# Last stage of a fused transformer kernel: block maxima and inverses of two pairs in a PSUM bank, two results earlier, TensorE by pairs

## The chip, the cores and the metric

The kernel runs on one core of a Trainium2 chip. Times are device microseconds of one execution. TensorE does the matrix products, VectorE (DVE) and ScalarE (ACT) the elementwise work, GpSimd (POOL) more elementwise work, and SyncE (SP) issues the transfers. SBUF is the working memory, PSUM the eight banks into which TensorE writes; a bank holds 512 fp32 numbers in each of 128 partitions.

## The reference, cut to what matters

Four layers follow each other on x, 1024 tokens (4 x 256) of 512 numbers: a cross attention with 32 heads, a mixture of 64 expert biases, a second cross attention, and a linear layer whose operands are rounded to a 4-bit format. Each adds tanh(gate) times its output to x, and reads a layer norm of x. The change touches the last layer alone:

```python
def quantize_mxfp4(t):
    tb = t.reshape(shp[:-1] + (shp[-1] // 32, 32))
    amax = jnp.max(jnp.abs(tb), axis=-1, keepdims=True)
    shared_exp = jnp.floor(jnp.log2(safe_amax)) - 2
    scale = jnp.exp2(shared_exp)
    v = tb / scale
    e = jnp.clip(jnp.floor(jnp.log2(jnp.maximum(jnp.abs(v), 2.0 ** -10))), 0.0, 2.0)
    step = jnp.exp2(e - 1.0)
    q = jnp.clip(jnp.round(jnp.abs(v) / step) * step, 0.0, 6.0) * jnp.sign(v)
    return (q * scale).reshape(shp)
...
out = jnp.einsum('bsk,nk->bsn', quantize_mxfp4(x), quantize_mxfp4(weight)) + bias
...
x = x + jnp.tanh(g_ffn[1]) * ffn(layernorm(x), weight, bias)
```

So each row of 512 is cut into 16 blocks of 32; the largest magnitude of a block gives a power of two, and each number is rounded to one of eight magnitudes times that power.

## The kernel before, in words

Every engine has a program of its own, written out by hand in order; engines wait for each other through counting semaphores (`wait_ge`), and an instruction that must see the output of the one before it on VectorE waits through `link`. Nothing reorders the instructions of an engine.

The 1024 tokens are 8 tiles of 128 rows (`xs[:, t, :]`). The second attention runs over slots; its last slots are written `at(g, s, GROUPS, 0)` to `(GROUPS, 2)`, and there the work of the last layer is put in between on each engine. The last layer takes the tiles in 4 pairs (`PAIRS`), tiles 2p and 2p + 1 in pair p. For a pair:

- `pair_stats` (VectorE) and `pair_rstd` (GpSimd, L1572 and L1574) make mean and inverse deviation; `pair_centred` (ScalarE, L1582) writes x minus mean, or rather its negative, to `qv`.
- `pair_units` (VectorE) finds the maxima of the 32 blocks of the pair (L1590), scales them (L1593, one instruction per tile), cuts the exponent out of them (L1596, L1597), makes the factor for the way back (L1599) and multiplies the pair by the inverse (L1603, one per tile). The three small arrays are `am[:, p, 0..2, :]` in SBUF, 32 numbers per partition.
- `pair_steps` (VectorE) clamps the pair (L1610) and makes the rounding constant in `qa` (L1612, L1613).
- The rounding itself is one addition, one subtraction and one multiplication that writes bf16 to `xqb`. For pairs 0 and 1 (`POOL_PAIRS = 2`) GpSimd does it (`pair_rounded_pool`, L1618, L1620, L1622), for pairs 2 and 3 VectorE (`pair_rounded`, L1627, L1628, L1630).
- `ffn_transpose` (TensorE, L1676) transposes a tile's 4 blocks of 128 columns into `t_bank[i % 2]`, `ffn_copy` (ScalarE, L1683) copies them to `xqT`, and `product` (TensorE, L1690 x4 and L1691 for the bias) writes to `ffn_bank[t % 6]`.
- `result` (VectorE, L1657) adds tanh(gate) times the bank to `xs`, and SP writes the tile out (L1977).

The order on GpSimd is: rounding of pair 0, variance of pair 2, rounding of pair 1, variance of pair 3. On ScalarE the copy of tile 0, then `pair_centred` of pair 3, then the copies of tiles 1 to 7. On VectorE, after pair 1's `pair_steps` and the last two accumulations of the attention (L1355, L1359), pairs 2 and 3 follow in full, and then the eight results:

```python
for p in range(POOL_PAIRS, PAIRS):
    pair_units(dve, p)
    pair_steps(dve, p)
    pair_rounded(dve, p)
for t in range(TILES):
    result(t)
```

On TensorE the transposes of tile t + 1 stand ahead of product t. The six banks of `ffn_bank` are the attention's; `o_bank[0]` takes the attention's last output (L1355 reads it), `o_bank[1]` is free from the last transpose of the weights on.

Of the kernel before, what the change touches and what calls it, by code (L numbers as in the profile page):

```python
# [8 lines left out]
U32 = mybir.dt.uint32  # L9
ALU = mybir.AluOpType  # L10
# [9 lines left out]
TILES = BATCH * SEQ // P  # L20
# [6 lines left out]
EXP_MASK = 0x7F800000  # L27
# [4 lines left out]
def build(nc, x, ctx_in, mask, g_xattn, g_ffn, wq, wo, wkv, qn, kn, rw, rb, eb, fw, fb, out):  # L32
    with ExitStack() as ctx:
# [3 lines left out]
        def sem(name):  # L37
            return ctx.enter_context(nc.semaphore(name))


        def bank(name):
            return ctx.enter_context(nc.psum_tensor(name, [P, 512], F32))

        s_bank = [bank(f"s_bank{i}") for i in range(2)]
        t_bank = [bank(f"t_bank{i}") for i in range(2)]
        o_bank = [bank(f"o_bank{i}") for i in range(2)]
        q_bank = bank("q_bank")
        d_bank = bank("d_bank")
# [6 lines left out]
        with ExitStack() as over_xT:  # L55
            def sbx(name, shape, dt=F32):
                return over_xT.enter_context(nc.sbuf_tensor(name, shape, dt))
            am = sbx("am", [P, TILES // 2, 3, 2 * DM // QBLK])
# [112 lines left out]
        def wait(eng, s, v, cap=None):  # L171

            if isinstance(v, int):
                v = v if cap is None else min(v, cap)
                if v <= 0:
                    return
            eng.wait_ge(s, v)
# [1203 lines left out]
        def link(dve, ins):  # L1381

            steps["chain"] += 1
            ins.then_inc(chain, 1)
            dve.wait_ge(chain, steps["chain"])
# [145 lines left out]
        POOL_PAIRS = 2  # L1531

        NBLK = DM // QBLK
# [12 lines left out]
        fq_copied = sem("fq_copied")  # L1546
        ffn_mm = sem("ffn_mm")
        ffn_done = sem("ffn_done")
        ffn_bank = [s_bank[0], s_bank[1], o_bank[1], q_bank, d_bank, o_bank[0]]

        def quant_bank(i):

# [2 lines left out]
        def blocks(ap):  # L1555
            return ap.rearrange("p t (b k) -> p (t b) k", k=QBLK)
# [5 lines left out]
        def pair_stats(dve, p):  # L1562

            dve.wait_ge(st_ready, TILES + 2 * p + 2)
            for t in range(2 * p, 2 * p + 2):
                ins = dve.bn_aggr(mv[:, t, :], st6[:, t, :])
            ins.then_inc(pvar_ready, 1)
# [8 lines left out]
        def pair_centred(act, p):  # L1576
# [5 lines left out]
                ins = act.activation(qv[:, p, i, :], xs[:, t, :], ACT.Identity, bias=mv[:, t, 0:1], scale=-1.0)  # L1582
            ins.then_inc(centred, 1)

        def pair_units(dve, p):

            largest, twice, inverse = [am[:, p, j, :] for j in range(3)]
            v = qv[:, p, :, :]
            dve.wait_ge(centred, p + 1)
            link(dve, dve.tensor_reduce(largest, blocks(v), AX.X, ALU.max, apply_absolute_value=True))  # L1590
            dve.wait_ge(prstd_ready, p + 1)
            for i in range(2):
                ins = dve.tensor_scalar(largest[:, i * NBLK:(i + 1) * NBLK], largest[:, i * NBLK:(i + 1) * NBLK],  # L1593
                                        rstd[:, 2 * p + i:2 * p + i + 1], LEAST, ALU.mult, ALU.max)
            link(dve, ins)
            dve.tensor_scalar(twice.bitcast(U32), largest.bitcast(U32), EXP_MASK, None, ALU.bitwise_and)  # L1596
            link(dve, dve.tensor_scalar(inverse.bitcast(U32), largest.bitcast(U32), EXP_MASK, EXP_MASK,  # L1597
                                        ALU.bitwise_and, ALU.bitwise_xor))
            dve.tensor_scalar(twice, twice, -0.5, None, ALU.mult)  # L1599
            for i in range(2):  # L1600
                row = v[:, i, :].rearrange("p (b k) -> p b k", k=QBLK)
                unit = inverse[:, i * NBLK:(i + 1) * NBLK].unsqueeze(2).to_broadcast([P, NBLK, QBLK])
                ins = dve.scalar_tensor_tensor(out=row, in0=row, scalar=rstd[:, 2 * p + i:2 * p + i + 1], in1=unit,  # L1603
                                               op0=ALU.mult, op1=ALU.mult)
            link(dve, ins)

        def pair_steps(dve, p):

            v, a = qv[:, p, :, :], qa[:, p % 2, :, :]
            link(dve, dve.tensor_scalar(v, v, 3.0, -3.0, ALU.min, ALU.max))  # L1610
            wait(dve, fq_pool, p - 1)
            link(dve, dve.tensor_scalar(a.bitcast(U32), v.bitcast(U32), EXP_MASK, None, ALU.bitwise_and))  # L1612
            dve.tensor_scalar(a, a, 0.5, ROUND, ALU.max, ALU.mult).then_inc(r_ready, 1)  # L1613
# [10 lines left out]
        def pair_rounded(dve, p):  # L1624
            v, a = qv[:, p, :, :], qa[:, p % 2, :, :]
            dve.wait_ge(r_ready, p + 1)
            link(dve, dve.tensor_tensor(v, v, a, ALU.add))  # L1627
            link(dve, dve.tensor_tensor(v, v, a, ALU.subtract))  # L1628
            dve.wait_ge(fq_mm, 2 * (p - 1))
            dve.tensor_tensor(blocks(xqb[:, p % 2, :, :]), blocks(v), wide(1, p), ALU.mult).then_inc(fq_dve, 1)  # L1630
# [23 lines left out]
        def ffn_dve(dve):  # L1654
            def result(t):
                dve.wait_ge(ffn_mm, t + 1)
                dve.scalar_tensor_tensor(out=xs[:, t, :], in0=ffn_bank[t % 6][:, :], scalar=tgf[:, 1:2],  # L1657
                                         in1=xs[:, t, :], op0=ALU.mult, op1=ALU.add).then_inc(ffn_done, 1)

            pair_stats(dve, 3)  # L1660
            for p in range(POOL_PAIRS, PAIRS):
                pair_units(dve, p)
                pair_steps(dve, p)
                pair_rounded(dve, p)
            for t in range(TILES):
                result(t)

        def ffn_transpose(pe, i):
            p = i // 2
            if p < POOL_PAIRS:  # L1670
                pe.wait_ge(fq_pool, p + 1)
            else:
                pe.wait_ge(fq_dve, p - POOL_PAIRS + 1)
            wait(pe, fq_copied, i - 1)
            for c in range(NC):
                mm = pe.transpose(quant_bank(i)[:, c * P:(c + 1) * P], xqb[:, i // 2 % 2, i % 2, c * P:(c + 1) * P],  # L1676
                                  identb[:, :])
            mm.then_inc(fq_mm, 1)
# [6 lines left out]
        def ffn_pe(pe):  # L1685
            def product(t):
                pe.wait_ge(fq_copied, t + 1)
                wait(pe, ffn_done, t - 5)
                for c in range(NC):
                    pe.matmul(ffn_bank[t % 6][:, :], xqT[:, t % 2, c, :], wfT[:, c, :], start=c == 0, stop=False)  # L1690
                pe.matmul(ffn_bank[t % 6][:, :], ones_b[:, :], fb_rows[:, :], start=False, stop=True).then_inc(ffn_mm, 1)  # L1691
            pe.wait_ge(fb_ready, 4)
            pe.wait_ge(w_copied, WT)
            for t in range(TILES):
                ffn_transpose(pe, t)
                if t == 4:
                    pe.wait_ge(layers[1].d_acc, UNITS)
                if t >= 1:
                    product(t - 1)
            product(TILES - 1)  # L1700

        def ffn_act(act):
            ffn_copy(act, 0)
# [366 lines left out]
```

## Time and profile before

| | us |
|---|---|
| median of 3 runs | 1421.86 (1421.54 to 1423.15) |
| the profiled execution's own time | 1423.81 |
| its span in the profile | 1422.0 |
| busy: TensorE, VectorE, ScalarE, GpSimd | 1344.5, 967.6, 862.3, 867.4 |

The span is what the profile shows of one execution, from its first to its last instruction; around it lie 1.8 us that no row shows. Busy times are sums over the whole span, so they say little of the last 45 us, which the change touches; there the timelines are to be read. A row with x2 is two instructions put together, its length from the start of the first to the end of the last.

### The profile page before, as it was taken

To read this page: it belongs to the slowest core of one execution; us is meant where nothing else is said; L and a number is where in the kernel's file an instruction comes from. 1 tells how busy PE (TensorE), PEld (TensorE's weight loads), DVE (VectorE), ACT (ScalarE), POOL (GpSimd) and SP (SyncE) were. 2 spreads that over 40 slices of the span, in tenths; PEclk is the share of its full clock that TensorE was granted. 3 is DMA by queue.
4 is the path that set the end of the run, shared out by engine and by line. 5 is a ranking of instruction groups with operands and counts; after the bars stand their busy time and mean duration, and the time that the engine had idled before them with its cause. 6 is when DMAs were issued, how large, how long until landed. Compare 5 with 4: busy or idle time off the path is not lost.

```text
span 1422.0 us, 26109 instructions
## 1 busy us (share of the span) xinstructions
PE 1344.5 (95%) x7592; PEld 1147.4 (81%) x7592; DVE 967.6 (68%) x2402; ACT 862.3 (61%) x2250; POOL 867.4 (61%) x1061
## 2 busy tenths in 40 slices
PE   6899999999999999999999989899999999999864
PEld 5788888888888888888888777677888888888742
DVE  6455656565656665665665666679778777777998
ACT  3565565665565566656665653576777777777641
POOL 7575575575575674764764554367766766667552
PEclk9999999999999999999999998899999999999975
DMA  3010010010010100100110010111211111111001
GB/s 128 9 60 16 1 60 16 9 50 15 22 43 9 37 30 7 37 30 7 39 35 15 24 47 8 38 45 46 75 37 37 52 45 52 52 39 43 8 1 59
DMA packets 27877, 49.01 MB, mean 34 GB/s; under 512 B 4145, under 2 KB 4401, under 8 KB 27826
## 3 DMA queue, kind: packets, MB, share of 16 engines
q1 hardware_dynamic: 27826, 48.38, 10.7%
q8 instruction: 25, 0.41, 0.1%
q14 instruction: 26, 0.21, 0.0%
HBM read 46.27 MB, written 2.10 MB: 34 GB/s over the span
## 4 chain that ended last, share of the span: by engine, by line
PE 80%; DVE 11%; ACT 3%; POOL 3%; issue 2%; DMA 0%; DVEq 0%; SPq 0%; ACTq 0%; POOLq 0%
PE q_bank L302 9%; PE q_bank L304 9%; PE q_bank L303 9%; PE d_bank L304 7%; PE d_bank L302 6%; PE d_bank L303 6%; PE o_bank L302 4%; PE o_bank L304 3%; PE o_bank L303 3%; PE t_bank L531 3%; PE s_bank L1066 3%; PE s_bank L302 3%; PE s_bank L303 2%; PE s_bank L304 2%; PE o_bank L343 2%
## 5 line engine op out<-in xcount | busy, mean ns | idle before, releaser
L471 POOL TENSOR_TENSOR probs<-probs,rs 128x512 f32<-128x512 f32 x128 | 133.8, 1045 | 198.4 <-DVE rs L804 198.3
L689 ACT ACTIVATE probs<-s_bank,nb,rq 128x320 f32<-128x320 f32 x256 | 156.8, 620 | 157.3 <-DVE nb L795 157.2
L302 PE MATMUL q_bank<-xT_lo,wq_hi 128*128 128x512 f32 x480 | 194.9, 406 | 5.6 <-DVE vc_lo L905 3.9
L304 PE MATMUL q_bank<-xT_hi,wq_hi 128*128 128x512 f32 x480 | 189.3, 394 | 0.0
L303 PE MATMUL q_bank<-xT_hi,wq_lo 128*128 128x512 f32 x480 | 188.8, 393 | 0.0
L318 POOL TENSOR_TENSOR rq<-rq_var,mhalf 128x8 f32<-128x8 f32 x64 | 105.7, 1652 | 86.6 <-DVE rq_var L351 86.6
L326 POOL TENSOR_TENSOR sq<-sq 128x512 f32<-128x512 f32 x64 | 82.6, 1291 | 118.4 <-ACT sq L334 118.4
L844 DVE TENSOR_TENSOR qT_lo<-q_bank,qT_hi 128x512 fp32r<-128x512 f32 x60 | 41.5, 692 | 165.9 <-ACT sq L334 165.9
L334 ACT ACTIVATE sq<-q_bank 64x512 f32<-64x512 f32 x240 | 142.4, 593 | 9.1 <-PE t_bank L343 6.0
L791 DVE TENSOR_REDUCE nmx<-s_bank 128x1 f32<-128x320 f32 x256 | 113.1, 482 | 2.6 <-PE s_bank L304 0.6
L302 PEld LDWEIGHTS q_bank<-xT_lo,wq_hi 128*128 128x128 f32 x480 | 90.4, 188 | 28.5 <-DVE vc_lo L905 6.1
L304 PEld LDWEIGHTS q_bank<-xT_hi,wq_hi 128*128 128x128 f32 x480 | 90.1, 188 | 21.1
L303 PEld LDWEIGHTS q_bank<-xT_hi,wq_lo 128*128 128x128 f32 x480 | 90.6, 189 | 18.4
L302 PE MATMUL d_bank<-wo_lo,oT_hi 128*128 128x512 f32 x252 | 99.8, 396 | 0.4 <-POOL wo_lo L433 0.3
L701 ACT CAST pT_hi<-t_bank 128x512 fp32r<-128x512 f32 x128 | 69.0, 592 | 51.4 <-PE t_bank L531 51.3
L304 PE MATMUL d_bank<-wo_hi,oT_hi 128*128 128x512 f32 x252 | 99.5, 395 | 0.0
L303 PE MATMUL d_bank<-wo_hi,oT_lo 128*128 128x512 f32 x252 | 99.2, 394 | 0.0
L1332 DVE TENSOR_TENSOR vw_lo<-o_bank,vw_hi 64x512 fp32r<-64x512 f32 x128 | 87.7, 685 | 4.3 <-ACT vw_hi L1238 2.6
L302 PE MATMUL s_bank<-kT_lo,qT_hi 128*128 128x320 f32 x256 | 86.9, 340 | 1.2 <-DVE qT_lo L844 1.2
L814 DVE TENSOR_TENSOR pT_lo<-t_bank,pT_hi 128x512 fp32r<-128x512 f32 x128 | 82.3, 684 | 1.4 <-ACT pT_hi L701 1.4
L1243 ACT CAST qT_hi<-q_bank 128x512 fp32r<-128x512 f32 x60 | 35.2, 587 | 77.8 <-PE q_bank L304 77.8
L1238 ACT CAST vw_hi<-o_bank 64x512 fp32r<-64x512 f32 x128 | 74.5, 582 | 8.7 <-PE o_bank L304 7.8
(362 smaller groups left out, 4231.5 us busy)
## 6 DMA issues: line engine op xcount, KB each, us to landing
raw_a<-in_wq SPq DMA_DIRECT2D x64, 256.0 KB, 2.6
raw_a<-in_wkv SPq DMA_DIRECT2D x32, 256.0 KB, 2.7
raw_o<-in_wo SPq DMA_DIRECT2D x32, 256.0 KB, 2.7
raw_o<-in_wo SPq DMA_DIRECT2D x8, 512.0 KB, 4.0
raw_a<-in_wo SPq DMA_DIRECT2D x8, 512.0 KB, 3.5
xs<-in_x SPq DMA_DIRECT2D x8, 256.0 KB, 4.9
out<-xs SPq DMA_DIRECT2D x8, 256.0 KB, 2.1
fwv<-in_fw SPq DMA_DIRECT2D x4, 256.0 KB, 2.4
```

Source lines behind the costliest of these rows:

```text
L302: pe.matmul(dst, lhs[0], rhs[1], start=start, stop=False)
L303: pe.matmul(dst, lhs[1], rhs[0], start=False, stop=False)
L304: return pe.matmul(dst, lhs[0], rhs[0], start=False, stop=stop)
L318: pool.tensor_tensor(rq[:, head:head + 2, half * 4:half * 4 + 4], rq_var[:, :, :].rearrange("p t h -> p h t"), mhalf[:, :].rearrange("p (h ...
L326: pool.tensor_tensor(sq[:, 0, :], sq[:, 0, :], sq[:, 1, :], ALU.add).then_inc(L.sq_sum, 1)
L334: ins = act.activation(sq[pos * 64:pos * 64 + 64, r, :], query_bank(g, s)[r * 64:r * 64 + 64, :], ACT.Square)
L471: pool.tensor_tensor(p2[:, :, 0:256], p2[:, :, 0:256], r2.to_broadcast([P, 2, 256]), ALU.mult)\
L689: act.activation(probs[:, par, j, 0:320], s_bank[j % 2][:, 0:320], ACT.Exp, bias=nb[:, par, j:j + 1], scale=rq[:, head, tile:tile + 1], ac ...
L791: dve.tensor_reduce(nmx[:, par, j:j + 1], s_bank[j % 2][:, 0:320], AX.X, ALU.max, negate=True)\
L814: dve.tensor_tensor(pT[1][:, j, :], bank[:, :], pT[0][:, j, :].bitcast(F32), ALU.subtract)\
L1238: ins = act.copy(hi, o_bank[0][rows, :])
L1332: ins = dve.tensor_tensor(lo, o_bank[0][rows, :], hi.bitcast(F32), ALU.subtract)
```

## The change

`pair_blocks` chooses where the three small arrays of a pair lie. For pairs 1 and 2 (`BESIDE_POOL`) they are three pieces of 32 numbers in `o_bank[1]`, 96 for each pair; the factor for the way back is still written to `am[:, p, 1, :]`, which the rounding reads. For pairs 0 and 3 they stay in `am`. Tiles 2 and 5 swap their banks, so that `o_bank[1]` takes a product only at tile 5. Results 0 and 1 move on VectorE from the end to between `pair_units` and `pair_steps` of pair 2. TensorE transposes two tiles and then makes both products; the wait for the attention's accumulations stands ahead of product 2 instead of product 3.

```diff
--- before.py
+++ after.py
@@ -1546,7 +1546,8 @@
         fq_copied = sem("fq_copied")
         ffn_mm = sem("ffn_mm")
         ffn_done = sem("ffn_done")
-        ffn_bank = [s_bank[0], s_bank[1], o_bank[1], q_bank, d_bank, o_bank[0]]
+        ffn_bank = [s_bank[0], s_bank[1], o_bank[0], q_bank, d_bank, o_bank[1]]
+        BESIDE_POOL = range(1, POOL_PAIRS + 1)
 
         def quant_bank(i):
 
@@ -1582,9 +1583,16 @@
                 ins = act.activation(qv[:, p, i, :], xs[:, t, :], ACT.Identity, bias=mv[:, t, 0:1], scale=-1.0)
             ins.then_inc(centred, 1)
 
+        def pair_blocks(p):
+
+            if p in BESIDE_POOL:
+                at = (p - 1) * 3 * 2 * NBLK
+                return [o_bank[1][:, at + j * 2 * NBLK:at + (j + 1) * 2 * NBLK] for j in range(3)]
+            return [am[:, p, j, :] for j in (0, 2, 1)]
+
         def pair_units(dve, p):
 
-            largest, twice, inverse = [am[:, p, j, :] for j in range(3)]
+            largest, inverse, power = pair_blocks(p)
             v = qv[:, p, :, :]
             dve.wait_ge(centred, p + 1)
             link(dve, dve.tensor_reduce(largest, blocks(v), AX.X, ALU.max, apply_absolute_value=True))
@@ -1593,10 +1601,10 @@
                 ins = dve.tensor_scalar(largest[:, i * NBLK:(i + 1) * NBLK], largest[:, i * NBLK:(i + 1) * NBLK],
                                         rstd[:, 2 * p + i:2 * p + i + 1], LEAST, ALU.mult, ALU.max)
             link(dve, ins)
-            dve.tensor_scalar(twice.bitcast(U32), largest.bitcast(U32), EXP_MASK, None, ALU.bitwise_and)
+            dve.tensor_scalar(power.bitcast(U32), largest.bitcast(U32), EXP_MASK, None, ALU.bitwise_and)
             link(dve, dve.tensor_scalar(inverse.bitcast(U32), largest.bitcast(U32), EXP_MASK, EXP_MASK,
                                         ALU.bitwise_and, ALU.bitwise_xor))
-            dve.tensor_scalar(twice, twice, -0.5, None, ALU.mult)
+            dve.tensor_scalar(am[:, p, 1, :], power, -0.5, None, ALU.mult)
             for i in range(2):
                 row = v[:, i, :].rearrange("p (b k) -> p b k", k=QBLK)
                 unit = inverse[:, i * NBLK:(i + 1) * NBLK].unsqueeze(2).to_broadcast([P, NBLK, QBLK])
@@ -1660,9 +1668,12 @@
             pair_stats(dve, 3)
             for p in range(POOL_PAIRS, PAIRS):
                 pair_units(dve, p)
+                if p == POOL_PAIRS:
+                    result(0)
+                    result(1)
                 pair_steps(dve, p)
                 pair_rounded(dve, p)
-            for t in range(TILES):
+            for t in range(2, TILES):
                 result(t)
 
         def ffn_transpose(pe, i):
@@ -1691,13 +1702,13 @@
                 pe.matmul(ffn_bank[t % 6][:, :], ones_b[:, :], fb_rows[:, :], start=False, stop=True).then_inc(ffn_mm, 1)
             pe.wait_ge(fb_ready, 4)
             pe.wait_ge(w_copied, WT)
-            for t in range(TILES):
+            for t in range(0, TILES, 2):
                 ffn_transpose(pe, t)
-                if t == 4:
+                ffn_transpose(pe, t + 1)
+                if t == 2:
                     pe.wait_ge(layers[1].d_acc, UNITS)
-                if t >= 1:
-                    product(t - 1)
-            product(TILES - 1)
+                product(t)
+                product(t + 1)
 
         def ffn_act(act):
             ffn_copy(act, 0)
```

On VectorE, pair 2 reads as follows before. `am` are the small arrays in SBUF, `qv` the pair, `qa` the rounding constants.

```order
L1590 TENSOR_REDUCE am<-qv 128x32
L1593 TENSOR_SCALAR am<-am,rstd 128x16 x2
L1596 TENSOR_SCALAR am<-am 128x32
L1597 TENSOR_SCALAR am<-am 128x32
L1599 TENSOR_SCALAR am<-am 128x32
L1603 SCALAR_TENSOR_TENSOR qv<-qv,rstd,am 128x512 x2
L1610 TENSOR_SCALAR qv<-qv 128x1024
L1612 TENSOR_SCALAR qa<-qv 128x1024
L1613 TENSOR_SCALAR qa<-qa 128x1024
```

The same place on VectorE in the changed kernel, where `o_bank` is the PSUM bank and L1665 is the line of `result`:

```order
L1598 TENSOR_REDUCE o_bank<-qv 128x32
L1601 TENSOR_SCALAR o_bank<-o_bank,rstd 128x16 x2
L1604 TENSOR_SCALAR o_bank<-o_bank 128x32
L1605 TENSOR_SCALAR o_bank<-o_bank 128x32
L1607 TENSOR_SCALAR am<-o_bank 128x32
L1611 SCALAR_TENSOR_TENSOR qv<-qv,rstd,o_bank 128x512 x2
L1665 SCALAR_TENSOR_TENSOR xs<-s_bank,tgf,xs 128x512 x2
L1618 TENSOR_SCALAR qv<-qv 128x1024
L1620 TENSOR_SCALAR qa<-qv 128x1024
L1621 TENSOR_SCALAR qa<-qa 128x1024
```

The small steps name the bank instead of `am`, and two results have come in ahead of the clamp (L1610, now L1618); pair 1 changes in the same way, without the results. On TensorE the last tiles read as follows before; L1676 are transposes, L1690 and L1691 a product.

```order
L1676 MATMUL t_bank<-identb,xqb 128x128 x4
L1690 MATMUL o_bank<-wfT,xqT 128x512 x4
L1691 MATMUL o_bank<-fb_rows,ones_b 128x512
L1676 MATMUL t_bank<-identb,xqb 128x128 x4
L1690 MATMUL s_bank<-wfT,xqT 128x512 x4
L1691 MATMUL s_bank<-fb_rows,ones_b 128x512
L1690 MATMUL s_bank<-wfT,xqT 128x512 x4
L1691 MATMUL s_bank<-fb_rows,ones_b 128x512
```

The last tiles on TensorE in the changed kernel, from product 4 on:

```order
L1701 MATMUL d_bank<-wfT,xqT 128x512 x4
L1702 MATMUL d_bank<-fb_rows,ones_b 128x512
L1701 MATMUL o_bank<-wfT,xqT 128x512 x4
L1702 MATMUL o_bank<-fb_rows,ones_b 128x512
L1687 MATMUL t_bank<-identb,xqb 128x128 x8
L1701 MATMUL s_bank<-wfT,xqT 128x512 x4
L1702 MATMUL s_bank<-fb_rows,ones_b 128x512
L1701 MATMUL s_bank<-wfT,xqT 128x512 x4
L1702 MATMUL s_bank<-fb_rows,ones_b 128x512
```

Product 5 (into `o_bank`) has moved from between the transposes of tiles 6 and 7 to ahead of both; the same holds for products 1 and 3 and the pairs behind them.

## Rows read from the trace of the kernel before

**Rows 1.** The page of the profiled execution, its first line.

```profile
span 1422.0 us, 26109 instructions
```

**Rows 2.** Chain that ended last, from 1376 us: start, length in us, engine, tile, line.

```profile
1379.23 1.90 DVE am L1593 x2
...
1381.15 1.82 DVE am L1596
```

**Rows 3.** Timeline of VectorE, pair 1: start, us, engine, line, operation, out<-in, shapes.

```profile
1378.01 1.19 DVE L1590 TENSOR_REDUCE am<-qv 128x32 f32<-128x1024 f32 x1
1379.23 1.89 DVE L1593 TENSOR_SCALAR am<-am,rstd 128x16 f32<-128x16 f32 x2
1381.15 1.82 DVE L1596 TENSOR_SCALAR am<-am 128x32 uint32<-128x32 uint32 x1
...
1383.19 1.41 DVE L1603 SCALAR_TENSOR_TENSOR qv<-qv,rstd,am 128x512 f32<-128x512 f32 x2
1384.63 0.75 DVE L1355 SCALAR_TENSOR_TENSOR xs<-q_bank,tgx,xs 128x512 f32<-128x512 f32 x1
...
1386.03 0.68 DVE L1610 TENSOR_SCALAR qv<-qv 128x1024 f32<-128x1024 f32 x1
...
1387.47 0.69 DVE L1613 TENSOR_SCALAR qa<-qa 128x1024 f32<-128x1024 f32 x1
```

**Rows 4.** Timeline of GpSimd, 1378 to 1396 us.

```profile
1378.58 2.37 POOL L1620 TENSOR_TENSOR qv<-qv,qa 128x1024 f32<-128x1024 f32 x1
1381.03 1.91 POOL L1622 TENSOR_TENSOR xqb<-qv,am 128x1024 bf16<-128x1024 f32 x1
1382.91 0.23 POOL L1572 TENSOR_SCALAR mv<-mv 128x2 f32<-128x2 f32 x1
1383.23 1.28 POOL L1574 TENSOR_TENSOR rstd<-mv,mhalf 128x2 f32<-128x2 f32 x1
...
1393.09 1.91 POOL L1622 TENSOR_TENSOR xqb<-qv,am 128x1024 bf16<-128x1024 f32 x1
```

**Rows 5.** Timeline of VectorE, pair 2.

```profile
1389.75 1.19 DVE L1590 TENSOR_REDUCE am<-qv 128x32 f32<-128x1024 f32 x1
1390.97 2.21 DVE L1593 TENSOR_SCALAR am<-am,rstd 128x16 f32<-128x16 f32 x2
...
1396.69 0.69 DVE L1610 TENSOR_SCALAR qv<-qv 128x1024 f32<-128x1024 f32 x1
```

**Rows 6.** Timeline of VectorE, pair 3.

```profile
1402.54 1.21 DVE L1590 TENSOR_REDUCE am<-qv 128x32 f32<-128x1024 f32 x1
...
1406.02 0.69 DVE L1610 TENSOR_SCALAR qv<-qv 128x1024 f32<-128x1024 f32 x1
```

**Rows 7.** Timeline of TensorE, last tiles.

```profile
1412.01 0.61 PE L1676 MATMUL t_bank<-identb,xqb 128*128 128x128 bf16 x4 [4.11 <-DVE xqb L1630]
...
1414.97 1.91 PE L1690 MATMUL s_bank<-wfT,xqT 128*128 128x512 bf16 x4
1416.67 0.63 PE L1691 MATMUL s_bank<-fb_rows,ones_b 65*128 65x512 bf16 x1
```

**Rows 8.** Timeline of VectorE, the last result.

```profile
1418.80 0.75 DVE L1657 SCALAR_TENSOR_TENSOR xs<-s_bank,tgf,xs 128x512 f32<-128x512 f32 x1 [0.70 <-PE s_bank L1691]
```

**Rows 9.** Lines 351 and 795: ns min/median/max, first and last start; timelines near 611.

```profile
L351 DVE TENSOR_SCALAR rq_var<-o_bank x32: 155/156/168, 39.9 to 815.4; 128x8 f32<-128x8 f32 x32
...
L795 DVE TENSOR_TENSOR nb<-nmx,rq x128: 160/161/1057, 48.6 to 849.3; 128x2 f32<-128x2 f32 x128
...
611.21 0.16 DVE L351 TENSOR_SCALAR rq_var<-o_bank 128x8 f32<-128x8 f32 x1
...
610.37 1.04 POOL L471 TENSOR_TENSOR probs<-probs,rs 128x512 f32<-128x512 f32 x1 [1.28 <-DVE rs L804]
```

**Rows 10.** Timeline of ScalarE.

```profile
1389.87 1.33 ACT L1582 ACTIVATE qv<-xs,mv 128x512 f32<-128x512 f32 x2 [5.77 <-DVE mv L1566]
...
1412.65 0.59 ACT L1683 COPY xqT<-t_bank 128x512 bf16<-128x512 bf16 x1 [6.19 <-PE t_bank L1676]
```

## The prediction

> **What bounds the kernel now.** I read the span and the engines' shares first, then the chain that ended last over the stretch that the diff touches, then the timelines of VectorE and GpSimd side by side, last those of ScalarE and TensorE. The span is 1422.0 us [rows 1]. The diff touches only the last 45 us, and there VectorE sets the end: the chain goes through its instructions one after another from 1378 to 1412, and two of its pieces are out of proportion. L1593 and L1596 work on 16 and 32 numbers per partition, yet they hold the chain for 1.90 and 1.82 us [rows 2]. The two timelines say why. In pair 1 L1593 comes up at 1379.23 and is done at 1381.12 [rows 3]; GpSimd's L1620 ends at 1378.58 + 2.37 = 1380.95, and L1622 begins at 1381.03 [rows 4]. L1596 comes up at 1381.15 and ends at 1382.97 [rows 3], L1622 at 1381.03 + 1.91 = 1382.94 [rows 4]. So each waits for the GpSimd instruction then in work. Pair 2 repeats it, with 2.21 us for L1593 [rows 5] beside GpSimd's second rounding [rows 4]. Pair 3, with GpSimd idle, needs 1402.54 to 1406.02 = 3.48 us from the block maxima (L1590) to the clamp (L1610) [rows 6]; pair 1 needs 1378.01 to 1384.63 = 6.62 for the same instructions [rows 3], pair 2 1389.75 to 1396.69 = 6.94 [rows 5]. The holds cost 3.14 and 3.46 us of chain. After VectorE's last product operand TensorE sets the end: from its transposes at 1412.01 [rows 7] to the last result at 1418.80 [rows 8] are 6.79 us.
>
> **Do PSUM operands escape the hold?** The diff puts maxima, power and inverse of pairs 1 and 2 into a PSUM bank. The nearest row is L351, a small TENSOR_SCALAR that reads PSUM: 32 instances between 155 and 168 ns, and the one at 611.21 lies inside GpSimd's L471, 610.37 to 611.41; L795, as small but with two SBUF inputs, has a median of 161 ns and a maximum of 1057 [rows 9]. So held instructions exist in this trace, and the form with PSUM is not among them. I take no hold. What is not shown is the same instruction with its output in PSUM too, and SCALAR_TENSOR_TENSOR (L1603) with the inverse from PSUM. Per-instruction extra cost: none by L351 (156 ns, where SBUF forms take 161). I take 0 and keep up to 0.05 us on each of pair 1's eight instructions for the range; in pair 2 some slack hides it (below).
>
> The Trainium skill, page "SBUF — State Buffer", section "Who interferes with whom", says that an instruction of VectorE with at most one SBUF input and outside the two-port modes does not contend with GpSimd, while a two-port one is blocked for the whole of a GpSimd instruction that came first. By that rule the small steps go free, which L351's maximum of 168 ns supports; but it speaks against the change at the clamp (L1610), which stays SBUF to SBUF and would now meet GpSimd's next two instructions; what that makes of the sum is rival B.
>
> **The sum, step by step.** (1) Pair 1's block maxima start at 1378.01 as before. With 3.48 us they end at 1381.49. Between there and the clamp stand an accumulation and its statistics, 1384.63 to 1386.03 = 1.40 [rows 3], so the clamp comes up at 1382.89. GpSimd's L1622 ends at 1382.94: the clamp loses 0.05. Clamp, mask and rounding constant take 1386.03 to 1387.47 + 0.69 = 1388.16, 2.13 us [rows 3]. New end 1385.07, 3.09 earlier.
>
> (2) GpSimd rounds pair 1 as soon as that is done. It ended at 1393.09 + 1.91 = 1395.00 [rows 4], 6.84 after 1388.16; now 1391.91.
>
> (3) VectorE meanwhile: 1388.16 to 1389.75 = 1.59 [rows 3, 5] to pair 2's maxima, which start at 1386.66 and take 3.48: 1390.14. Then come results 0 and 1, which the change puts here. A result costs 0.75 [rows 8]: result 0 ends at 1390.89. Result 1 needs product 1, and this is the one new wait. ScalarE centres pair 3 0.12 after pair 2's maxima begin, for 1.33 us [rows 5, 10], 1386.78 to 1388.11; its copy of tile 1 stands behind that and costs 0.59 [rows 10], 1388.70; TensorE, which now has product 1 right behind product 0 and no longer behind the transposes of pair 1, needs 2.33 us (1414.97 to 1416.67 + 0.63) [rows 7]: 1391.08. Result 1 ends at 1391.83. Pair 2's clamp is queued behind it, and so is all the rest of VectorE's work; but until 1391.91 the clamp would be held by GpSimd's L1622 in any case. The two results, 1.5 us of work, thus lie in a hold, and 0.08 us is the slack. The clamp starts at 1391.91 instead of 1396.69 [rows 5]: 4.78 earlier.
>
> (4) Behind both roundings GpSimd does the variance and the power of the next pair, L1572 and L1574. They now stand beside the wide steps that go from SBUF to SBUF with one input. Lower bound of the loss 0: at 1383.19 L1603 ran beside them at 1.41 for two [rows 3] while L1574 took 1.28 [rows 4]. Upper bound: to the end of L1574, 1383.23 + 1.28 = 1384.51, which is 1.57 behind 1382.94 [rows 4]. The row that is nearest, L1603, shows no loss, but has another form; I take 0.35 at each of the two places, 0.70.
>
> (5) From the clamp of pair 2 to the transposes of pair 3, 1396.69 to 1412.01 = 15.32 us [rows 5, 7], VectorE works alone, in SBUF as before: kept. Tiles 2 to 5 have all their TensorE and ScalarE work hidden under it.
>
> (6) The tail. Before, TensorE put product 5 between the transposes of tiles 6 and 7. Now eight transposes come first, ScalarE's copy of tile 6 starts 0.64 after the first (1412.65 against 1412.01) and takes 0.59 [rows 7, 10], product 6 starts 1.28 after the first transpose. Four matmuls take 1416.67 - 1414.97 = 1.70 [rows 7], so five 2.13: product 7 starts at 3.41 and is done 2.33 later, at 5.74; result 7 at 5.79 instead of 6.79. Gain 1.00. In the old run the last product went faster, 1.50 from the end of product 6 (1417.30) to result 7 [rows 7, 8]; if the same came back here, the gain would be 1.6; lower bound 0.9. Results 2 to 5, at most 3.0 us, fit ahead of result 6 at 3.66. The output transfers behind result 7 are kept.
>
> The two swapped banks and the earlier wait for the accumulations cost nothing: the last accumulation now ends near 1385.9 and product 2 can't start before 1392; without that cover a late product 2 would still delay only tile 2's result, after 1407.
>
> Sum: 4.78 - 0.70 + 1.00 = 5.08 us. The profiled execution took 1423.81 (span 1422.0) and would come out at 1418.7; the median of the runs is 1421.86, so I forecast 1416.8.
>
> The Trainium skill, page "VectorE: DVE Perf Modes", section on the TRN2 errata, gives an instruction from PSUM a fixed term of 120 cycles against 58 from SBUF. An estimate from that page at its 0.96 GHz is 0.065 us more for each of pair 1's eight instructions, 0.5 us, and the sum would be 1417.3; the 156 ns of L351 [rows 9] do not show such a term, so I leave it out.
>
> **Rivals.** *A, the hold stays.* If the form with output or second input in PSUM still needs what GpSimd holds, L1603 for instance, pair 1's first multiplication waits to 1380.95 and its second to 1382.94, ending near 1383.65, a gain of 0.95. In pair 2 the same, and the results come on top: 0.55 earlier in all. With the tail 1.55: 1420.3. Should every step be held, pair 2 would lose about what the tail gains: 1421.9. For it: no row has these exact operands. Against it: L351.
>
> *B, GpSimd's pair of small instructions holds the clamp in full,* 1.57 at both places: 4.78 - 3.14 + 1.00 = 2.64, so 1419.2.
>
> *C, product 1 is late.* If something keeps it behind GpSimd's rounding as before, where it could only follow the transposes of pair 1, it would end about 2.8 us after 1391.91, and the clamp would start at 1395.5: 1.2 + 1.0 gives 1419.7. Against it stands the new order on TensorE. It costs one for one from 1391.16 on.
>
> *D, slower than before: PSUM is dear for small VectorE instructions.* Eight in pair 1 and eight in pair 2 follow each other through semaphores. With c us more on each, the chain loses 16 c less the 0.08 of slack, against a gain of 5.08: from c = 0.32 the change gains nothing; at c = 0.55 the time is 1425.5. For it: no row shows write and read back through PSUM in a chain. Against it: 156 ns for a whole instruction.
>
> **How the numbers follow.** A change of this kernel can be told from none at about 0.2%, 2.8 us. The forecast's own range goes from 1415.4 (no loss in (4), tail 1.6) to 1418.2 (0.85 lost at each place, 0.4 in PSUM, tail 0.9). I give it 0.82, B 0.07, A 0.05, C 0.03, D 0.03. The range from 1415.3 to 1419.3 takes in B and leaves out 0.11 besides the forecast's misses. Faster by more than 0.2%: the forecast, 0.82. Within: A, B and C, 0.15. Slower: D, 0.03.
>
> **What the profile would show.** Right: in pairs 1 and 2 the steps after the maxima at 0.2 us each while GpSimd rounds; no VectorE row of 1.8 us left; result 0 and 1 near 1390 to 1392; pair 2's clamp near 1392.3, right behind GpSimd's L1622; last result about 5.8 us after the transposes of tile 6. Wrong: L1603's successor above 1 us (A), the clamp of either pair at 1.5 us or more (B), VectorE idle ahead of result 1 (C), small PSUM steps at 0.4 us or more (D). The forecast fails most easily at (4), where the wide steps meet GpSimd's small ones.

## The result, and the profile after

| | before | changed |
|---|---|---|
| median us, 19 runs each | 1421.54 (1415.92 to 1425.14) | 1413.92 (1408.49 to 1420.84) |
| ratio, 95% interval | | 0.9952 (0.9939 to 0.9966) |
| profiled execution, its span | 1423.81, 1422.0 | 1418.74, 1416.9 |
| stage: start of pair 1's maxima to start of the last result | 1378.01 to 1418.80 = 40.79 | 1378.85 to 1413.75 = 34.90 |

The change makes the kernel faster by 0.48%, 6.8 us, with an interval from 4.8 to 8.7 (this is the ratio, taken over all runs; the two medians happen to lie 7.6 us apart). The forecast was 5.1 us faster, 1416.8, with a range from 1415.3 to 1419.3; the median lies 1.4 us under the range, so the forecast of the time was wrong, while "faster by more than 0.2%" came true. The stage, which is the part that differs, became 5.89 us shorter in the trace. Since the start of the stage moves between executions, all places below are counted from it.

VectorE's timeline in the changed kernel, pairs 1 and 2 and the last result (L1598 is the old L1590, L1601 the old L1593, L1604 the old L1596, L1618 the clamp, L1665 a result):

```profile
1378.85 1.20 DVE L1598 TENSOR_REDUCE o_bank<-qv 128x32 f32<-128x1024 f32 x1
1380.09 0.39 DVE L1601 TENSOR_SCALAR o_bank<-o_bank,rstd 128x16 f32<-128x16 f32 x2
1380.51 0.20 DVE L1604 TENSOR_SCALAR o_bank<-o_bank 128x32 uint32<-128x32 uint32 x1
...
1382.38 0.75 DVE L1355 SCALAR_TENSOR_TENSOR xs<-q_bank,tgx,xs 128x512 f32<-128x512 f32 x1
...
1383.78 0.73 DVE L1618 TENSOR_SCALAR qv<-qv 128x1024 f32<-128x1024 f32 x1
...
1385.27 0.69 DVE L1621 TENSOR_SCALAR qa<-qa 128x1024 f32<-128x1024 f32 x1
...
1387.55 1.19 DVE L1598 TENSOR_REDUCE o_bank<-qv 128x32 f32<-128x1024 f32 x1
...
1391.07 1.41 DVE L1665 SCALAR_TENSOR_TENSOR xs<-s_bank,tgf,xs 128x512 f32<-128x512 f32 x2
1392.40 0.96 DVE L1618 TENSOR_SCALAR qv<-qv 128x1024 f32<-128x1024 f32 x1
...
1413.75 0.75 DVE L1665 SCALAR_TENSOR_TENSOR xs<-s_bank,tgf,xs 128x512 f32<-128x512 f32 x1 [1.38 <-PE s_bank L1702]
```

This answers [rows 3], [rows 5] and [rows 8]. The scalings that stood for 1.89 us take 0.39, the exponent cut that stood for 1.82 takes 0.20. Pair 1 needs 1378.85 to 1382.38 = 3.53 us from maxima to the accumulation, pair 2 1387.55 to 1391.07 = 3.52. No small step waits any more, and none is dearer than in SBUF by more than 0.02 us. The clamp of pair 2 is 0.96 long instead of 0.69.

GpSimd's timeline in the changed kernel (L1628 and L1630 are the old L1620 and L1622, L1573 and L1575 the old L1572 and L1574):

```profile
1379.39 2.39 POOL L1628 TENSOR_TENSOR qv<-qv,qa 128x1024 f32<-128x1024 f32 x1
1381.87 1.91 POOL L1630 TENSOR_TENSOR xqb<-qv,am 128x1024 bf16<-128x1024 f32 x1
1383.74 0.22 POOL L1573 TENSOR_SCALAR mv<-mv 128x2 f32<-128x2 f32 x1
1384.05 1.23 POOL L1575 TENSOR_TENSOR rstd<-mv,mhalf 128x2 f32<-128x2 f32 x1
...
1390.89 1.91 POOL L1630 TENSOR_TENSOR xqb<-qv,am 128x1024 bf16<-128x1024 f32 x1
1392.78 0.66 POOL L1573 TENSOR_SCALAR mv<-mv 128x2 f32<-128x2 f32 x1
1393.52 1.33 POOL L1575 TENSOR_TENSOR rstd<-mv,mhalf 128x2 f32<-128x2 f32 x1
```

This answers [rows 4]. The roundings take what they took, 2.39 and 1.91, although VectorE now works beside them. The clamp of pair 2 comes up at 1392.40 and is held until L1630 ends at 1390.89 + 1.91 = 1392.80. Then the clamp goes first: the small L1573 lasts 0.66 instead of 0.23, so it is GpSimd that waits. At pair 1 L1573 is 0.04 us ahead of the clamp (1383.74 against 1383.78) and takes its usual 0.22; the clamp lasts 0.73 instead of 0.68. L1575, which follows at both places beside VectorE's wide steps, takes 1.23 and 1.33.

TensorE's timeline in the changed kernel, the last two tiles:

```profile
1407.98 1.03 PE L1687 MATMUL t_bank<-identb,xqb 128*128 128x128 bf16 x8 [5.92 <-DVE xqb L1638]
1409.66 1.49 PE L1701 MATMUL s_bank<-wfT,xqT 128*128 128x512 bf16 x3 [0.65 <-DVE xs L1665]
1410.94 0.63 PE L1702 MATMUL s_bank<-fb_rows,ones_b 65*128 65x512 bf16 x1
1411.37 1.91 PE L1701 MATMUL s_bank<-wfT,xqT 128*128 128x512 bf16 x4
1413.08 0.63 PE L1702 MATMUL s_bank<-fb_rows,ones_b 65*128 65x512 bf16 x1
```

This answers [rows 7]. From the eight transposes to the last result (1413.75) are 5.77 us. The matmuls of both products stand 0.43 us apart (product 6 shows three of its four, one record is missing), and the granted clock of this stretch is the lower level, 1.2 GHz:

```profile
1402.20:1407.90 5.70, 0.00 (x0) 0.00 (x0) 5.53 (x7) 0.00 (x0) 0.00 (x0) 0.91 0.00 0
1408.00:1413.70 5.70, 5.05 (x17) 2.08 (x18) 3.31 (x5) 1.07 (x2) 0.00 (x0) 0.50 0.58 215
```

The first row is the wait for VectorE's last operand: no matmul in it, clock 0.91. The second is the tail, clock 0.50. (Columns: stretch, its length, busy time and instructions of TensorE's matmuls and weight loads, VectorE, ScalarE, GpSimd, granted clock, DMA share, GB/s.)

### The profile page after: what moved, and what is told of

It reads as the page before. It is cut to its first block, busy times and chain, and to the rows that moved or that the text cites. A ratio compares the mean times of both kernels' runs of the same rounds, so it can differ in the third digit from the quotient of the medians.

```text
span 1416.9 us, 26108 instructions
## 1 busy us (share of the span) xinstructions
PE 1343.6 (95%) x7590; PEld 1148.6 (81%) x7592; DVE 961.2 (68%) x2402; ACT 861.1 (61%) x2250; POOL 866.4 (61%) x1061
## 4 chain that ended last, share of the span: by engine, by line
PE 77%; DVE 11%; POOL 4%; ACT 4%; issue 3%; DMA 1%; DVEq 0%; SPq 0%; ACTq 0%; POOLq 0%
PE q_bank L302 9%; PE q_bank L304 9%; PE q_bank L303 9%; PE d_bank L302 6%; PE d_bank L304 6%; PE d_bank L303 6%; PE o_bank L302 4%; PE o_bank L304 3%; PE o_bank L303 3%; PE s_bank L1066 3%; PE t_bank L531 3%; PE s_bank L302 2%; PE s_bank L304 2%; PE s_bank L303 2%; PE o_bank L343 2%
```

## The experiments

All kernels were timed against the kernel before on the same chip. Single executions of each of the two kernels spread over 9 to 13 us, so the stage of the profiled execution, where the copies agree within 0.5 us, carries the verdicts on parts.

| kernel | stage us | tail us | ratio, 95% interval |
|---|---|---|---|
| before, and again (E8) | 40.79, 40.78 | 6.79, 6.80 | 0.9999 (0.9977 to 1.0022) |
| changed; again (E7); third (E12) | 34.90, 34.92, 34.45 | 5.77, 5.78, 5.38 | 0.9952; 0.9966 (0.9945 to 0.9987); 0.9957 (0.9937 to 0.9977) |
| E1, PSUM only | 35.13 | 6.06 | 0.9956 (0.9931 to 0.9980) |
| E2, pairs only | 39.75 | 5.77 | 1.0010 (0.9990 to 1.0030) |
| E3, without pairs | 38.45 | 5.75 | 0.9995 (0.9973 to 1.0017) |
| E4, results not moved | 34.33 | 5.21 | 0.9956 (0.9937 to 0.9976) |
| E5, maxima alone in PSUM | 39.77 | 5.74 | 0.9993 (0.9969 to 1.0017) |
| E6, extra matmuls | 34.15 | 5.02 | 0.9941 (0.9915 to 0.9968) |
| E9, merged clamps | 33.39 | 5.77 | 0.9947 (0.9927 to 0.9966) |
| E10, both; again (E11) | 31.15, 31.16 | 3.46, 3.44 | 0.9950 (0.9933 to 0.9967); 0.9929 (0.9909 to 0.9949) |

The tail runs from the first transpose of tile 6 to the start of the last result.

**E1: PSUM alone.** Results and TensorE's order as before; the wait for the accumulations stays ahead of product 2, which the swapped bank needs.

```diff
-                if p == POOL_PAIRS:
-                    result(0)
-                    result(1)
...
-            for t in range(2, TILES):
+            for t in range(TILES):
...
-            for t in range(0, TILES, 2):
-                ffn_transpose(pe, t)
-                ffn_transpose(pe, t + 1)
-                if t == 2:
+            for t in range(TILES):
+                ffn_transpose(pe, t)
+                if t == 3:
                     pe.wait_ge(layers[1].d_acc, UNITS)
-                product(t)
-                product(t + 1)
+                if t >= 1:
+                    product(t - 1)
+            product(TILES - 1)
```

> Small arrays of pairs 1 and 2 in PSUM and the two banks swapped; results and TensorE's order as before. The measure is the stage: from the start of pair 1's block maxima to the start of the last result, 40.79 us before (1378.01 to 1418.80) and 34.90 after (1378.85 to 1413.75). Theory: the holds alone carry 4.8 us of it, since pair 2's clamp then waits for GpSimd's rounding of pair 1 with nothing to do; stage 36.0, clamp of pair 2 13.8 after the start, tail from the transposes of tile 6 unchanged at 6.8. Rival (the moved results carry a part of their own, as VectorE's work in the tail counts): the clamp of pair 2 near 12.3 and the stage above 37.

VectorE's timeline of E1, the last multiplications of pair 2 and its clamp, and GpSimd's third rounding step beside it:

```profile
1392.31 1.39 DVE L1611 SCALAR_TENSOR_TENSOR qv<-qv,rstd,o_bank 128x512 f32<-128x512 f32 x2
1393.73 2.29 DVE L1618 TENSOR_SCALAR qv<-qv 128x1024 f32<-128x1024 f32 x1
```

```profile
1393.57 1.91 POOL L1630 TENSOR_TENSOR xqb<-qv,am 128x1024 bf16<-128x1024 f32 x1
```

The clamp comes up 12.15 us into the stage and is held for 2.29, until GpSimd ends at 1395.48. So the holds alone bring all of VectorE's part: the transposes of tile 6 begin 29.07 into the stage, 29.13 in the changed kernel, 34.00 before. The stage is 35.13, 36.0 expected. The tail was expected unchanged and was 0.7 us shorter: its last product ran at 0.22 us a matmul (the last four in 1.03 us), in the old order of instructions, with a granted clock of 0.63 over the tail against 0.56 before. So it is not the order alone that moves the tail: TensorE's clock does too.

**E2: the order by pairs alone.** Only TensorE's loop is that of the changed kernel.

> Only TensorE's order by pairs; small arrays in SBUF, results at the end. Theory: holds of 3.1 and 3.5 us stay, tail 5.8 instead of 6.8, stage 39.8. Rival (TensorE's clock falls more in the longer gaps, or result 0 to 5 get in the way of product 6): tail 6.5 or more, stage 40.5 or more.

Stage 39.75, tail 5.77 at a granted clock of 0.50, pair 2's units 6.95 us: as the theory has it. This is the order's own share, 1.02 us of tail. In time 1.0 us is below what the runs tell; the ratio only says that it is no large gain.

**E3: without the order by pairs.** The changed kernel with TensorE's loop as in E1.

> The changed kernel with TensorE's order of before: product 1 stands behind the transposes of tile 2, which wait for GpSimd's rounding of pair 1. Theory: VectorE sits idle ahead of result 1 for about 3 us, the clamp of pair 2 starts 3.5 us later than in the changed kernel (17.3 after the start of the stage), tail 6.8, stage 39.4: the moved results need the order by pairs. Rival (result 1 isn't on the path, the clamp is): clamp at 14 to 15, stage 36 to 37.

VectorE's timeline of E3, results 0 and 1 and pair 2's clamp:

```profile
1381.88 0.75 DVE L1665 SCALAR_TENSOR_TENSOR xs<-s_bank,tgf,xs 128x512 f32<-128x512 f32 x1
1386.45 0.75 DVE L1665 SCALAR_TENSOR_TENSOR xs<-s_bank,tgf,xs 128x512 f32<-128x512 f32 x1 [3.82 <-PE s_bank L1702]
1387.12 0.68 DVE L1618 TENSOR_SCALAR qv<-qv 128x1024 f32<-128x1024 f32 x1
```

VectorE waits 3.82 us for product 1; the clamp stands 17.39 into the stage, 17.3 expected. This is the wait of rival C of the prediction, and the clamp stands where it puts it (1395.5, 17.5 into the stage). The moved results need the order by pairs; without it they give back more than half of the gain. The tail was expected at 6.8 and took 5.75, so the stage is 38.45 and not 39.4: TensorE's last product ran at 0.22 us a matmul, and the granted clock over the tail is 0.67 against 0.56 before. Here the clock takes off the tail, in the old order, what the order took off in E2.

GpSimd's L1575 in E3, while VectorE stands idle:

```profile
1383.89 0.71 POOL L1575 TENSOR_TENSOR rstd<-mv,mhalf 128x2 f32<-128x2 f32 x1
```

So in the 1.23 and 1.33 us of the changed kernel, and in the 1.28 of L1574 before [rows 4], some 0.5 to 0.6 are GpSimd waiting for VectorE.

**E4: results 0 and 1 back at the end.** The first two pieces of E1's diff.

> The changed kernel with results 0 and 1 back at the end. Theory: the two results only filled the wait for GpSimd's rounding, so the clamp of pair 2 starts no earlier (13.8 after the start of the stage); in the tail six results of 0.66 us end about 4.0 after the transposes, result 6 is late by at most 0.4, result 7 is not; stage 34.9, as in the changed kernel. Rival (VectorE's tail counts): stage 35.5 to 36.3.

The clamp is held from 12.21 on, 2.29 us, as in E1, and the transposes of tile 6 come at 29.12, 29.13 in the changed kernel. The two results fill a wait and are worth nothing to the stage. (The stage is 0.57 shorter than in the first trace of the changed kernel; TensorE's last product again ran faster, and the third trace of the changed kernel has 34.45.)

**E5: which operands are held.** Only the maxima in PSUM.

```diff
-                return [o_bank[1][:, at + j * 2 * NBLK:at + (j + 1) * 2 * NBLK] for j in range(3)]
+                return [o_bank[1][:, at:at + 2 * NBLK], am[:, p, 2, :], am[:, p, 1, :]]
```

> The changed kernel with only the block maxima in PSUM; power and inverse of pairs 1 and 2 in SBUF as before. Theory (an instruction is held when it goes from SBUF to SBUF, or reads two arrays in SBUF, while GpSimd works): the two scalings and the two exponent cuts read PSUM and run at 0.2 us; the factor (L1607, SBUF to SBUF) waits 0.9 us for GpSimd's second rounding step, and the multiplication by the inverse (two SBUF inputs) then waits for the third; pair 1's units take 6 to 6.6 us, near the 6.6 of before, and the clamp of pair 1 stands 7.5 to 8 after the start of the stage. Rival (only the instructions that touched the maxima were held): units 3.5 to 3.6 us, clamp at 4.9, stage as in the changed kernel.

VectorE's timeline of E5, pair 1, and GpSimd's beside it:

```profile
1375.73 1.19 DVE L1598 TENSOR_REDUCE o_bank<-qv 128x32 f32<-128x1024 f32 x1
...
1377.38 0.19 DVE L1604 TENSOR_SCALAR am<-o_bank 128x32 uint32<-128x32 uint32 x1
...
1377.70 0.99 DVE L1607 TENSOR_SCALAR am<-am 128x32 f32<-128x32 f32 x1
1378.61 3.05 DVE L1611 SCALAR_TENSOR_TENSOR qv<-qv,rstd,am 128x512 f32<-128x512 f32 x2
1381.70 0.75 DVE L1355 SCALAR_TENSOR_TENSOR xs<-q_bank,tgx,xs 128x512 f32<-128x512 f32 x1
```

```profile
1376.29 2.37 POOL L1628 TENSOR_TENSOR qv<-qv,qa 128x1024 f32<-128x1024 f32 x1
1378.74 2.38 POOL L1630 TENSOR_TENSOR xqb<-qv,am 128x1024 bf16<-128x1024 f32 x1
```

The cut that reads PSUM and writes SBUF (L1604) takes 0.19 us in the middle of L1628. The factor, SBUF to SBUF, waits for L1628's end at 1378.66. The two multiplications with both inputs in SBUF take 3.05 us instead of 1.40; one of them (0.74) got in ahead of L1630, which itself lasts 2.38 instead of 1.91, the other (2.39) waited for it. Pair 1's units take 1375.73 to 1381.70 = 5.97 us (6 to 6.6 expected), the clamp stands 7.37 into the stage (7.5 to 8), and the stage is 39.77: the holds come back, nearly whole. The Trainium skill, page "SBUF — State Buffer", section "Who interferes with whom", says which instructions contend: those with two SBUF inputs, while GpSimd reads SBUF, and those in a two-port mode; one SBUF input outside those modes goes free. E5 agrees for each form: 0.19, 0.99 and 3.05 us.

**E6: extra matmuls ahead of the tail.** TensorE is idle for 5.9 us ahead of its last transposes.

```diff
             for t in range(0, TILES, 2):
+                if t == TILES - 2:
+                    for _ in range(22):
+                        pe.matmul(t_bank[0][:, :], ones_b[:, :], fb_rows[:, :], start=True, stop=True)
                 ffn_transpose(pe, t)
```

> The changed kernel with 22 extra matmuls of TensorE (bias rows into a transposition bank, overwritten by the next transposes) between product 5 and the transposes of tile 6, where TensorE sat idle for 5.9 us. Theory: the tail is TensorE at its lower clock (0.43 us a matmul); kept busy it enters the tail at 0.21 to 0.22 us a matmul, and the tail shrinks from 5.8 to 3.5 us, stage 32.6, time 0.15% under the changed kernel (ratio near 0.994). Rival 1 (results and ScalarE's copies set the tail): 5.2 or more. Rival 2 (the extra matmuls run at the lower clock and end after VectorE): tail 5 or more, and transposes of tile 6 later than 0.1 us after the last operand.

TensorE's timeline of E6 around the last transposes:

```profile
1403.47 4.91 PE L1708 MATMUL t_bank<-fb_rows,ones_b 65*128 65x512 bf16 x22
1409.56 0.62 PE L1687 MATMUL t_bank<-identb,xqb 128*128 128x128 bf16 x8 [1.17 <-DVE xqb L1638]
1411.03 1.49 PE L1701 MATMUL s_bank<-wfT,xqT 128*128 128x512 bf16 x3 [0.85 <-DVE xs L1665]
...
1412.74 1.59 PE L1701 MATMUL s_bank<-wfT,xqT 128*128 128x512 bf16 x4
```

```profile
1403.50:1408.40 4.90, 4.88 (x23) 2.03 (x21) 4.70 (x7) 0.00 (x0) 0.00 (x0) 1.00 0.00 0
1409.60:1414.50 4.90, 4.05 (x17) 1.69 (x18) 3.29 (x5) 1.07 (x2) 0.00 (x0) 0.65 0.57 214
```

The extra matmuls end at 1408.38 and 1.17 us pass before the transposes. These run faster, product 6 does not: 0.43 us a matmul again (granted clock 0.65 over the tail), product 7 partly. The granted clock is still 1.00 in the gap and in the transposes, 0.66 between them and product 6, and 0.50 in product 6. The tail is 5.02, so neither the theory's 3.5 nor rival 1's 5.2; rival 2's tail of 5 is there, but not its cause, as the extra matmuls ran at 1.00 and ended ahead of VectorE's last operand. The 0.75 us that they gave is not much more than the 0.4 by which the changed kernel's own tails differ.

**E9: the clamp merged.** A step that VectorE's chain can do without.

```diff
-            link(dve, dve.tensor_scalar(v, v, 3.0, -3.0, ALU.min, ALU.max))
+            if p < POOL_PAIRS:
+                link(dve, dve.tensor_scalar(v, v, 3.0, -3.0, ALU.min, ALU.max))
...
-            link(dve, dve.tensor_tensor(v, v, a, ALU.add))
+            link(dve, dve.scalar_tensor_tensor(out=v, in0=v, scalar=3.0, in1=a, op0=ALU.min, op1=ALU.add))
...
-            dve.tensor_tensor(blocks(xqb[:, p % 2, :, :]), blocks(v), wide(1, p), ALU.mult).then_inc(fq_dve, 1)
+            dve.scalar_tensor_tensor(out=blocks(xqb[:, p % 2, :, :]), in0=blocks(v), scalar=-3.0, in1=wide(1, p),
+                                     op0=ALU.max, op1=ALU.mult).then_inc(fq_dve, 1)
```

> The changed kernel; for pairs 2 and 3, which VectorE rounds itself, the clamp (0.73 us from start to start) is gone as an instruction: the upper bound goes into the addition, the lower into the last multiplication, both now SCALAR_TENSOR_TENSOR. The result is the same, since a number of 3 to 4 rounds to 3 or 4 and is cut to 3. Theory (VectorE's chain sets the end from GpSimd's rounding of pair 1 to the tail): two clamps less, at most 0.1 us more on each of the four merged instructions, stage 33.6 to 33.9 against 34.9, ratio near 0.995. Rival (another engine waits in that stretch as well): stage 34.5 or more.

The merged instructions of pair 2:

```profile
1388.44 1.23 DVE L1636 SCALAR_TENSOR_TENSOR qv<-qv,qa 128x1024 f32<-128x1024 f32 x1
...
1390.96 1.22 DVE L1639 SCALAR_TENSOR_TENSOR xqb<-qv,am 128x1024 bf16<-128x1024 f32 x1
```

Stage 33.39, 1.51 less than the changed kernel's 34.90. The merged instructions cost 1.23 and 1.22 us, what the plain ones cost. This was the theory, at a little more than its best: VectorE's chain is the bound from GpSimd's end to the tail.

**E10 and E11: both.** E9 with E6's extra matmuls.

> The same with the 22 extra matmuls ahead of the last transposes, which took 0.75 us off the tail by themselves. TensorE's gap is shorter by 0.7 us, so the extra matmuls end about 0.5 us before the last operand. Theory: both gains add up, stage 32.8 to 33.2. Rival 1: with the shorter gap TensorE keeps its higher clock and the tail falls to 3.5 to 4, stage 31.5 to 32. Rival 2: the extra matmuls end behind the last operand and the stage is no better than without them, 33.7 or more.

> The kernel with merged clamps and extra matmuls once more, nothing edited, on one chip with the changed kernel. By its stage, 31.15 us against 40.79 before and 34.90 in the changed kernel, it should be 9.6 us under the kernel before (ratio 0.9932) and 3.7 us under the changed one. Rival (the extra matmuls or anything else cost time outside the stage): ratio again 0.995, level with the changed kernel.

TensorE's timeline of E11, from the extra matmuls on, and the granted clock in the two stretches (columns as above):

```profile
1407.79 4.91 PE L1710 MATMUL t_bank<-fb_rows,ones_b 65*128 65x512 bf16 x22
1412.54 0.61 PE L1689 MATMUL t_bank<-identb,xqb 128*128 128x128 bf16 x8
...
1414.70 1.03 PE L1703 MATMUL s_bank<-wfT,xqT 128*128 128x512 bf16 x4
1415.56 0.38 PE L1704 MATMUL s_bank<-fb_rows,ones_b 65*128 65x512 bf16 x1
```

```profile
1407.80:1412.50 4.70, 4.70 (x23) 2.11 (x22) 4.56 (x6) 0.00 (x0) 0.00 (x0) 1.00 0.00 0
1412.60:1416.00 3.40, 2.66 (x18) 1.26 (x17) 3.10 (x6) 1.07 (x2) 0.00 (x0) 1.00 0.63 234
```

Here the transposes follow the extra matmuls with no gap, the clock stays at 1.00, that is 2.4 GHz, the products run at 0.22 us a matmul, and the tail is 3.44 us: E10's rival 1, and not its theory (32.8 to 33.2). The extra matmuls did not end 0.5 us ahead of the last operand, as expected, but with it: the transposes start 27.7 into the stage, 27.6 in E9. The stage is 31.15 and 31.16 us in the two traces, 9.6 under the kernel before. E10's ratio, 0.9950, did not show it; the repeat's 0.9929 does, and its interval holds the 0.9932 that the stage gives. Beside the changed kernel on the same chip (E12) the medians are 1412.21 and 1415.79, 3.6 apart, 3.7 by the stages; the runs scatter too much for so close a match to be more than luck, and the two ratios' intervals overlap. By its stage this is the best version that was tried.

**E7, E8, E12: the two kernels unedited.**

> The changed kernel once more, nothing edited, beside the kernel before. Theory: the work ahead of the stage is the same in both kernels and varies from one execution to the next by some 10 us with TensorE's granted clock; the stage gives 5.9 us, so the ratio comes nearer to 0.9959 than the 0.9952 of before, with single runs between 1408 and 1421. Rival (the change also speeds up what is ahead of the stage): ratio 0.995 or lower, and the start of the stage 1 us or more earlier than in the kernel before on average over the traces.

> The kernel before once more, nothing edited, measured as a new kernel against itself. Theory: ratio within 0.15% of 1, its median anywhere from 1418 to 1424, and in its trace the same stage of 40.2 to 40.8 us with another start. Rival (its runs agree to 0.1%, as the three of before did): median within 1 us of 1421.86.

> The changed kernel a third time, beside it. By its stage 5.9 us under the kernel before: ratio 0.9959, within the interval; stage 34.2 to 34.9. Rival (more than the stage has changed): ratio under 0.995 once more.

The three ratios of the changed kernel are 0.9952, 0.9966 and 0.9957, with medians 1413.92, 1416.59 and 1415.79; the stage by itself gives 1 - 5.89/1421.5 = 0.9959. The kernel before measured against itself gives 0.9999, with single runs from 1416.69 to 1427.08. Its median, 1422.07, happens to be as near to 1421.86 as E8's rival asked, but its runs do not agree to 0.1%. Of E7's rival one half is seen and the other is not: its ratio of 0.995 or lower is not (0.9966), but the stage does start earlier on average, at 1378.85, 1373.31 and 1373.81 in the changed kernel's traces and at 1378.01 and 1377.09 in those of before. Yet the code ahead of the stage is the same in all kernels here, and over all eleven with PSUM the start has a mean of 1376.9, over the three without 1377.4, and reaches from 1369.73 to 1384.82. So nothing shows a gain ahead of the stage.

## Why the prediction was right or wrong

**The hold, and that PSUM operands escape it: right.** Small steps at 0.19 to 0.20 us beside GpSimd's roundings; E5 brings the hold back by moving operands.

**Steps (1) to (3): right within 0.1 us for the path.** Counted from the start of the stage: end of pair 1's steps forecast 7.06, measured 7.11; end of GpSimd's rounding 13.90, measured 13.95; start of pair 2's maxima 8.65, measured 8.70. Product 1 was done a little earlier than forecast: result 1 starts 12.89 into the stage where the forecast has 13.07, and starts right behind result 0. (The forecast's 1391.08 for product 1 holds 0.05 us that it does not name; in the changed kernel the last result starts 0.04 after the end of its product.) That the results lie in the wait for GpSimd is shown by E1 and E4, and that they would cost 3.5 us behind a late product 1 by E3.

**Step (4), the loss at GpSimd's small instructions: wrong in size, a term of the sum that failed.** The forecast took 0.35 at each place, 0.70. Measured: 0.05 at pair 1, where the clamp took 0.73 instead of 0.68, and none at pair 2, where it ended at 1393.36, 0.56 after GpSimd's L1630, less than its own usual length. The upper bound, 1.57, rested on L1574's 1.28 us; by the 0.71 of E3, 0.57 of these were GpSimd waiting for VectorE. At pair 2 the clamp that had been waiting went first. The rule of the Trainium skill, page "SBUF — State Buffer", section "Who interferes with whom", from which the prediction makes rival B (whichever starts first keeps the other out), agrees as far as the trace shows the order: that clamp came up at 1392.40, L1573 at 1392.78. The error was mine, in letting both of GpSimd's small instructions go ahead of the clamp at each place.

**Step (5): right,** 15.32 forecast; from 0.69 us before the end of pair 2's clamp, so at its usual length, to 1407.98 are 15.31. **Step (6): right, but less certain than its size says.** 5.79 forecast, 5.77 and 5.78 measured, but 5.38 in the third trace; the tail moves with TensorE's clock, which E1, E3, E4, E6 and E11 show. The 1.00 us of gain is the order's at the clock of the row that it was taken from (E2).

**The range: the step that failed most.** The sum with (4) at nothing gives 5.8 us and 1416.1, inside the range; what the stage shows is 5.9. The rest of the distance to 1413.92, 2.2 us, is but for that 0.1 in no part of the stage. The range's lower end, 1415.3, is the sum with nothing lost and the shorter tail; it has no term for how far a median moves from one set of runs to the next, and the median that it starts from is one of three runs that lay within 1.6 us of each other. Single runs of that kernel go from 1414.7 to 1427.9 us. Against the kernel before on the same chip the changed kernel's median came out 1.7 us under what the stage gives, then 0.9 over it (E7), then 1.3 under it (E12). Over all 43 runs of the changed kernel the median is 1415.0, and the mean lies 6.4 us (interval 5.1 to 7.6) under that of the 139 runs of the kernel before, which holds the 5.9 of the stage. So the 2.2 us are scatter as far as the runs tell. That the scatter goes with TensorE's granted clock fits the runs: over these runs a lower clock goes with a longer time (correlation -0.94 for the changed kernel, -0.91 for the kernel before). What sets that clock in a run was not tried, and stays open.

**The rivals.** A: not seen; with the inverse from PSUM L1611 takes 1.40 for two, and the hold comes back only with the operands in SBUF (E5). B: not seen, 0.05 us at one place. C: its wait made in E3, with the clamp where C puts it. D: not seen, 0.02 us an instruction at most; the estimate from the Trainium skill, page "VectorE: DVE Perf Modes", section on the TRN2 errata (0.065 us each) was not seen either.

## What to carry to other kernels

A small VectorE instruction that lasts as long as a GpSimd instruction beside it is being held; put small operands into a free PSUM bank. Here a TENSOR_SCALAR went free when its input lay there, and a SCALAR_TENSOR_TENSOR when one of its two inputs did; check each instruction, since those left wholly in SBUF bring the wait back (E5). A gain read from the stage that changed is worth more than one read from whole executions when their scatter is larger than the gain; ask how far single runs lie apart before setting a range, and give that scatter a term of its own. When an engine has to wait ahead of a last serial piece, fill the wait to its very end: the same extra matmuls gave 0.75 us with 1.2 us of gap behind them (one trace), 2.3 without a gap (two traces).

## What the runs showed of the hardware that was not expected

- After being held, VectorE's instruction went ahead of GpSimd's next one: L1573 lasted 0.66 us instead of 0.23. The hold goes both ways: in E5 GpSimd's L1630 grew from 1.91 to 2.38, and L1575 takes 0.71 alone, 1.23 and 1.33 beside VectorE's wide steps.
- SCALAR_TENSOR_TENSOR on 1024 numbers cost the 1.23 us of TENSOR_TENSOR, so a bound in it was free (E9).
- TensorE's clock held at 2.4 GHz in the tail only where matmuls ran right up to it (1.00 in E11, 0.65 in E6 behind a gap of 1.17 us, 0.50 in the changed kernel behind 5.9 us, 0.56 in its third trace behind 5.7).
